# Expert outputs added onto the output tensor by indirect DMAs, expert weights split ahead in attention, rows loaded two blocks ahead

## The chip, the cores and the metric

The kernel runs on one core of a Trainium2 chip. The metric is the device time of one execution in microseconds (us): the median of three timed executions. A profiled execution gives the trace.

## The reference

One layer of a vision tower, all in fp32. 32 images of 3 x 96 x 96 become 36 patch embeddings each (768 x 256 weights, bias, position), with a class token and one more token in front: 38 tokens an image, 1216 tokens of 256 features. Then

```
h = h + attention(layernorm(h)) @ w_u + b_u      # 16 heads of 64, causal inside an image
x = layernorm(h)
p = softmax(x @ W_router)                        # 8 experts; the 2 largest, renormalised
y = sum over the 2 chosen experts e of
      p_e * ((silu(x @ W_gate[e] + b_gate[e]) * (x @ W_up[e] + b_up[e])) @ W_out[e] + b_out[e])
out = h + y                                      # (32, 38, 256)
```

## The kernel before

Every matmul with trained weights is done as three matmuls on values split into a high part (the value rounded to fp32r) and a low part (the rest). ScalarE (ACT) mostly writes the high parts, VectorE (DVE) or GpSimd (POOL) subtracts for the low parts. Each engine runs its own program in order; all order between engines is by semaphores.

**Start.** The images of the first group, the patch weights and the four attention weights (1 MB each) are loaded, `w_q` and `w_v` from SyncE (SP), `w_k` and `w_u` from ACT's queue, behind the position rows `pos` (three DMAs of 37 rows, three of one row).

**Attention.** The images go in 4 groups of 8 (`GROUPS`), each in sub-blocks of 114, 114 and 76 rows (`NS`). `turn_steps` writes out an order of steps by hand: 19 values of `t`, 12 score tiles (`S`), their softmax (`exp`), transposes (`PT`), values (`AV`), projection (`proj`), second layer norm, and the embedding and q/k of the following group. Every engine walks the same list and does its share. `FIRST` prepares group 0, `LOOP` runs three times, `LAST` has no following group. The routing of a group (`route`, `choose` in parts 0 to 5, `rank`, `place`) runs one turn later. `scatter` on POOL writes the normalised rows of a group with six indirect DMAs into `Xs` in DRAM, at a slot of the region of each of the two experts. `split` steps in `LAST` split the weights of experts 0 and 1.

**Between.** After the last group its routing is done, its rows are scattered, the experts' counts and first block numbers are put in `tab`, each engine reads the bounds into registers (`all_bounds`), and the unused tail of each region in `Xs` is zeroed (`clear_tails`). DVE also computes where each token's two results will lie in `Ys` (`posy_i`).

**Experts.** Each expert's rows are handled in blocks of 128, 23 blocks in this data, by loops over `at[e]` to `at[e+1]`. PE's order in a block `j`: gate and up matmuls, the transposes of the rows of block `j+1` (`rows`), the output matmuls of block `j-1` (`outputs`), the transposes of the hidden values of `j`. SP loads the rows of `j+1` into the single tile `xs` when those of `j` are transposed. DVE adds biases, forms `hid` and adds `b_out` (`add_bo`, into one tile `ysb`); ACT does silu and the high parts and stores `ysb` to `Ys`. The weights of experts 2 to 7 come into two raw buffers, are rounded by ACT and DVE at the end of an expert and split by POOL (`split_lo`, three 128x1024 subtractions) beside the blocks.

**End.** When `Ys` is filled, POOL gathers its rows with 12 indirect DMAs for each token's first expert (from the moment expert 6 is done) and 12 for the second; DVE multiplies by the routing weight and adds onto `H`, and SP stores 12 pieces of the output.

## Time and profile before

| | us |
|---|---|
| three timed executions | 519.24, 514.95, 514.77 |
| median | 514.95 |
| the profiled execution, whole | 519.46 |
| its span (first to last instruction) | 517.5 |

Busy in the span: PE (matmul) 424.4 us, 82%; PE's weight loads 371.5; DVE 278.2; ACT 206.6; POOL 168.1. The DMA engines moved 45.15 MB, 87 GB/s on average. The granted clock of TensorE was 0.928 of full speed on average. All durations below are of the profiled execution. A row of the timeline has start, duration, engine, line, operation, tiles and count; in brackets stands the idle time before it and what ended it. A row that ends in q after the engine (SPq, ACTq) is the issue of a DMA.

### The profile page before, as it was taken

To read this page: it belongs to the slowest core of one execution; us is meant where nothing else is said; L and a number is where in the kernel's file an instruction comes from. 1 tells how busy PE (TensorE), PEld (TensorE's weight loads), DVE (VectorE), ACT (ScalarE), POOL (GpSimd) and SP (SyncE) were. 2 spreads that over 40 slices of the span, in tenths; PEclk is the share of its full clock that TensorE was granted. 3 is DMA by queue.
4 is the path that set the end of the run, shared out by engine and by line. 5 is a ranking of instruction groups with operands and counts; after the bars stand their busy time and mean duration, and the time that the engine had idled before them with its cause. 6 is when DMAs were issued, how large, how long until landed. Compare 5 with 4: busy or idle time off the path is not lost.

```text
span 517.5 us, 10147 instructions
## 1 busy us (share of the span) xinstructions
PE 424.4 (82%) x3032; PEld 371.5 (72%) x3032; DVE 278.2 (54%) x842; ACT 206.6 (40%) x534; POOL 168.1 (32%) x153
## 2 busy tenths in 40 slices
PE   1559999999999999999999998416999998999400
PEld 1458888997889988898988888315787876788300
DVE  3373374741565722666523664462677775777432
ACT  0427663435752436753435555201334442442100
POOL 3033022200051200042100447153067194552874
PEclk9979999999999999999999997756999998999855
DMA  7970021000110000010600120157354565332334
GB/s 198 361 279 8 6 84 31 4 2 2 59 56 4 0 1 1 1 49 8 236 1 1 35 87 11 28 159 262 99 172 126 188 193 189 96 82 64 93 97 119
DMA packets 29969, 45.15 MB, mean 87 GB/s; under 512 B 6016, under 2 KB 21025, under 8 KB 29790
## 3 DMA queue, kind: packets, MB, share of 16 engines
q1 hardware_dynamic: 13654, 19.20, 11.3%
q0 software_dynamic: 7824, 15.21, 9.8%
q10 hardware_dynamic: 8456, 10.36, 6.6%
q8 instruction: 12, 0.20, 0.1%
q14 instruction: 23, 0.19, 0.1%
HBM read 32.48 MB, written 12.22 MB: 86 GB/s over the span
## 4 chain that ended last, share of the span: by engine, by line
PE 60%; issue 13%; DMA 8%; POOL 7%; DVE 6%; ACT 3%; SPq 1%; ACTq 1%; POOLq 0%; DVEq 0%
PE bank L909 13%; PE bank L911 11%; PE bank L910 11%; PE bank L995 8%; PE bank L1019 5%; POOL raws L736 5%; DMA pos<-in_L_tok_pos_emb_dram 4%; PE bank L1006 3%; DMA xs<-Xs 3%; PE bank L1147 2%; PE bank L990 2%; DVE hid L1494 1%; PE bank L1031 1%; PE bank L918 1%; PE bank L1123 1%
## 5 line engine op out<-in xcount | busy, mean ns | idle before, releaser
L659 POOL DMA_INDIRECT Xs<-xn,pos_i x30 | 33.8, 1127 | 124.9 <-DVE pos_i L1283 117.3
L1369 DVE TENSOR_REDUCE rowmax<-bank 114x4 f32<-114x456 f32 (+1 forms) x48 | 27.6, 576 | 55.6 <-PE bank L995 53.6
L822 ACT ACTIVATE PP<-bank,nmax 114x114 f32<-114x114 f32 (+1 forms) x192 | 50.5, 356 | 7.8 <-DVE nmax L1373 7.4
L995 PE MATMUL bank<-KT,QT 64*114 64x114 f32 (+1 forms) x384 | 45.8, 259 | 0.0
L995 PEld LDWEIGHTS bank<-KT,QT 64*114 64x114 f32 (+1 forms) x384 | 37.8, 165 | 10.7 <-issue 10.7
L1019 PE MATMUL bank<-V,PP 114*114 114x65 f32 (+1 forms) x384 | 41.3, 251 | 0.2 <-ACT PP L832 0.2
L1019 PEld LDWEIGHTS bank<-V,PP 114*114 114x114 f32 (+1 forms) x384 | 38.8, 171 | 0.3 <-ACT PP L832 0.3
L676 POOL TENSOR_TENSOR Wgl<-raws,Wgh 128x1024 fp32r<-128x1024 f32 x8 | 19.2, 2394 | 58.2 <-ACT Wgh L860 53.6
L736 POOL DMA_INDIRECT raws<-Ys,posy_i x24 | 28.8, 1202 | 16.5 <-issue 16.5
L811 ACT ACTIVATE V<-bank 114x512 f32<-114x512 f32 (+1 forms) x24 | 14.3, 597 | 47.5 <-PE bank L911 47.5
L832 ACT ACTIVATE PP<-bank 114x456 f32<-114x456 f32 (+1 forms) x48 | 24.4, 509 | 20.0 <-PE bank L1006 19.8
L909 PE MATMUL bank<-Wuh,OTh 128*114 128x256 f32 (+1 forms) x96 | 29.1, 303 | 1.9 <-DVE OTl L1207 1.9
L909 PE MATMUL bank<-Woh,hTh 128*128 (+1 forms) x96 | 29.1, 303 | 1.5 <-DVE hTl L1498 1.5
L877 ACT ACTIVATE hTh<-bank 128x512 fp32r<-128x512 f32 x23 | 13.8, 599 | 39.5 <-PE bank L1147 39.5
L911 PE MATMUL bank<-Wuh,OTl 128*114 128x256 f32 (+1 forms) x96 | 28.5, 297 | 0.0
L910 PE MATMUL bank<-Wul,OTh 128*114 128x256 f32 (+1 forms) x96 | 28.5, 297 | 0.0
L686 POOL TENSOR_TENSOR rstd<-veps,minus_half 114x1 f32<-114x1 f32 (+1 forms) x12 | 7.6, 631 | 64.4 <-DVE veps L1305 64.4
L873 ACT ACTIVATE gact<-gsum 128x512 f32<-128x512 f32 x23 | 14.4, 627 | 33.4 <-DVE gsum L1489 33.4
L910 PE MATMUL bank<-Wol,hTh 128*128 (+1 forms) x96 | 27.2, 283 | 0.0
L911 PE MATMUL bank<-Woh,hTl 128*128 (+1 forms) x96 | 27.2, 283 | 0.0
L918 PE MATMUL bank<-ident,Xr 112*128 112x112 f32 x72 | 12.9, 301 | 15.4 <-DVE Xr L1295 9.5
L1006 PE MATMUL bank<-ident,PP 114*114 114x114 f32 (+1 forms) x192 | 25.3, 254 | 0.0
(201 smaller groups left out, 1264.0 us busy)
## 6 DMA issues: line engine op xcount, KB each, us to landing
Ys<-zero SPq DMA_DIRECT2D x1, 3584.0 KB, 20.6
X<-in_x_dram SPq DMA_DIRECT2D x24, 144.0 KB
raws<-in_L_ffn_W_gate_dram POOLq DMA_DIRECT2D x6, 512.0 KB, 4.4
raws<-in_L_ffn_W_up_dram POOLq DMA_DIRECT2D x6, 512.0 KB, 5.1
raws<-in_L_ffn_W_out_dram POOLq DMA_DIRECT2D x6, 512.0 KB, 6.5
Ys<-ysb ACTq DMA_DIRECT2D x24, 128.0 KB, 1.7
xs<-Xs SPq DMA_DIRECT2D x23, 128.0 KB, 2.1
bgu<-in_L_ffn_b_gate_dram ACTq DMA_DIRECT2D x6, 256.0 KB, 3.9
```

The source lines that it names most:

```text
L659: pool.indirect_dma_start(out=Xs, out_offset=bass.IndirectOffsetOnAxis(ap=pos_i[0:NS[s], k, s:s + 1], axis=0), in_=xn2[0:NS[s], s, :], in_ ...
L676: pool.tensor_tensor(lo, raw[k][:, j * 1024:(j + 1) * 1024], hi.bitcast(F32), ALU.subtract).then_inc(s_wlo, 1)
L736: pool.indirect_dma_start(out=gath[k][0:n, b, :], out_offset=None, in_=Ys, in_offset=bass.IndirectOffsetOnAxis(ap=posy_i[0:n, b // NSUB, k ...
L822: ins = act.activation(Pr[0:n, r, h * n:(h + 1) * n], T.bank_of(("S", i))[0:n, h * n:(h + 1) * n], ACT.Exp, bias=nmax[0:n, r, h:h + 1], sc ...
L832: act.activation(PT[0:n, r, 0:4 * n], T.bank_of(use)[0:n, 0:4 * n], ACT.Copy).then_inc(s_tpact, 1)
L909: pe.matmul(dst, a_hi, b_hi, start=first, stop=False)
L910: pe.matmul(dst, a_hi, b_lo, start=False, stop=False)
L911: return pe.matmul(dst, a_lo, b_hi, start=False, stop=last)
L995: ins = pe.matmul(dst[0:n, h * n:(h + 1) * n], QT[r, half * 4 + h, t], KT[r, half * 4 + h, t], start=False, stop=(h == 3))
L1006: ins = pe.transpose(T.bank_of(use)[0:n, h * n:(h + 1) * n], Pr[0:n, r, h * n:(h + 1) * n], ident[0:n, 0:n])
L1019: ins = pe.matmul(T.bank_of(use)[0:n, h * (HD + 1):(h + 1) * (HD + 1)], PT[0:n, r, h * n:(h + 1) * n], V[0:n, s, (half * 4 + h) * 2 + par, :],
L1369: dve.tensor_reduce(rowmax[0:n, r, :], T.bank_of(use)[0:n, 0:4 * n].rearrange("p (h k) -> p h k", h=4), AX.X, ALU.max).then_inc(s_rm, 1)
```

## The change

1. **Output.** `Ys`, the gathers, the final additions and `posy_i` are gone. When a sub-block's attention is projected, SP stores `h` to the output at once (`store_rows`), so `H` holds two groups only. Each scattered row carries, behind its 256 features, the 8 routing weights and its token number (`ROW` = 272 floats). In the expert phase DVE multiplies `hid` and `b_out` by the row's weight. POOL adds each block onto the output with an indirect DMA that accumulates (`scatter_add`); each one waits until the one before has landed. `ysb` is a ring of 4 tiles, which POOL copies to `res` first.
2. **Padding.** `clear_tails` is gone. `fill` writes all of `Xs` (8 x 1408 rows of 1088 B, 12.3 MB) once, from ACT's queue after `FIRST`; padding rows carry token numbers out of range, which the indirect DMA skips. The scatters of later turns wait for it.
3. **Weights.** Those of experts 2 to 7 are split during the three `LOOP` turns in 36 pieces of 128x512: SP loads a piece, ACT rounds it, DVE subtracts, SP stores both parts to `WS` in DRAM. The expert phase loads split weights (3 MB an expert) three experts ahead into three buffers, expert 2 from SP, 3 to 7 from ACT's queue at the end of experts 0 to 4.
4. **Rows.** SP loads the rows of a block into `xr`, two tiles, up to two blocks ahead, together with their weights and token numbers (`iw`, 64 B a row). ACT copies `xr` to `xs` (`take_rows`).
5. **Start.** The four attention weights are all issued by SP; the position rows and the bias rows go in DMAs of 32 rows and a rest.
6. **Routing.** `choose` has five parts, all ahead of `place`; part 5 is gone.

```
+PIECE_AT = (0, 1, 7, 8, 9, 10, 13, 14, 15, 16, 17, 18)
...
+                if t in PIECE_AT and following:
+                    add("piece", PIECE_AT.index(t))
...
+        def fill(eng):
+            eng.wait_ge(s_dset, NDSET)
+            eng.wait_ge(s_iota, 2)
+            eng.dma_start(Xs[0:EXPERTS * REGION, :].rearrange("(b p) e -> p b e", p=P),
+                          pads[:].rearrange("p (b e) -> p b e", b=1).broadcast_to([P, EXPERTS * REGION // P, ROW])
+                          ).then_inc(s_fill, 16)
...
+        def load_weights(eng, e):
+            k = e % 3
+            for i, done in enumerate((s_wg[k], s_wp[k])):
+                eng.dma_start(Wgp[k][:, :, i * 1024:(i + 1) * 1024].bitcast(F32),
+                              WS[e, :, :, i * 1024:(i + 1) * 1024].rearrange("a p n -> p a n")).then_inc(done, 16)
+            eng.dma_start(Wo[:, e, :, :].bitcast(F32), WS[e, :, :, 2048:3072].rearrange("a p n -> p a n")).then_inc(s_wo[k], 16)
...
-            load_w(sp, 0)
-            load_w(sp, 2)
+            for n in range(4):
+                load_w(sp, n)
...
+            def piece(g, t):
+                n = g * PIECES + t
+                store_piece(sp, n)
+                if n + 2 < (GROUPS - 1) * PIECES:
+                    if n:
+                        sp.wait_ge(s_pst[(n - 1) % RING], (n - 1) // RING * 16 + 16)
+                    load_piece(sp, n + 2)
...
                 with sp.Fori(at[e], at[e + 1]) as j:
-                    sp.wait_ge(s_bT, j + 1)
-                    sp.dma_start(xs[:], Xs[bass.ds(row, P), :]).then_inc(s_xs, 16)
+                    wait_first(sp, s_xs, j * 16 + 16)
+                    wait_first(sp, s_xc, j + 1)
+                    sp.dma_start(xr_of(j), Xs[bass.ds(row, P), 0:EMB]).then_inc(s_xs, 16)
+                    sp.wait_ge(s_iw, j * 16 + 16)
+                    sp.dma_start(iw[:, bass.ds(j + 1, 1), :].rearrange("p a n -> p (a n)"),
+                                 Xs[bass.ds(row, P), EMB:ROW]).then_inc(s_iw, 16)
...
+            def scatter_add(c, k, earlier):
+                j = (c + even).with_bounds(min_val=0, max_val=MAXBLOCKS)
+                wait_first(pool, s_iw, j * 16 + 16)
+                pool.tensor_copy(idx[k][:], iw[:, bass.ds(j, 1), EXPERTS:EXPERTS + 1].rearrange("p a n -> p (a n)")
+                                 .bitcast(U32)).then_inc(s_idx, 1)
+                wait_first(pool, s_ysb, j + 1)
+                pool.tensor_copy(res[k][:], ring(j)).then_inc(s_res, 1)
+                wait_first(pool, s_idx, c + 1)
+                wait_first(pool, s_res, c + 1 + NRING)
+                if earlier is not None:
+                    wait_first(pool, s_sct[1 - k], earlier)
+                pool.indirect_dma_start(out=outd, out_offset=bass.IndirectOffsetOnAxis(ap=idx[k][:, 0:1], axis=0),
+                                        in_=res[k][:], in_offset=None, bounds_check=TOKENS - 1, oob_is_err=False,
+                                        compute_op=ALU.add).then_inc(s_sct[k], 16)
...
+            with pool.Fori(1, pairs) as p:
+                scatter_add(2 * p, 0, p * 16)
+                scatter_add(2 * p + 1, 1, p * 16 + 16)
...
             def add_bo(j, e):
                 dve.wait_ge(s_y, j + 1)
-                dve.wait_ge(s_yst, j * 16 + 1)
-                dve.tensor_tensor(ysb[:], bank[4][:, 0:EMB],
-                                  bo[:, bass.ds(e, 1), :].rearrange("p a n -> p (a n)"), ALU.add).then_inc(s_ysb, 1)
+                dve.wait_ge(s_res, j + 1)
...
+                dve.scalar_tensor_tensor(out=ysb[:, bass.ds(j % NRING, 1), :].rearrange("p a n -> p (a n)"),
```

## Rows read from the trace of the kernel before

**Rows 1.** The page, part 2: busy tenths and clock in 40 slices
```profile
PE   1559999999999999999999998416999998999400
PEclk9979999999999999999999997756999998999855
```
**Rows 2.** Busy time by stage (us, then each engine, clock, DMA share, GB/s)
```profile
125.00:198.00 73.00, 71.38 (x582) 64.06 (x581) 37.83 (x143) 36.04 (x110) 12.23 (x15) 1.00 0.07 21
486.00:517.50 31.50, 0.00 (x0) 0.00 (x0) 10.84 (x25) 0.00 (x0) 20.29 (x17) 0.52 0.38 104
```
**Rows 3.** The end: timeline of DVE and POOL; page, part 5; chain, last piece
```profile
485.66 0.42 DVE L1484 TENSOR_TENSOR ysb<-bank,bo 128x256 f32<-128x256 f32 x1 [2.10 <-DMA Ys<-ysb]
476.83 1.16 POOL L736 DMA_INDIRECT raws<-Ys,posy_i  x1 [0.30 <-issue]
L736 POOL DMA_INDIRECT raws<-Ys,posy_i x24 | 28.8, 1202 | 16.5 <-issue 16.5
510.04 3.81 DMA raws<-Ys,posy_i
```
**Rows 4.** The page, part 6: DMA issues, KB each, median us to landing
```profile
Ys<-zero SPq DMA_DIRECT2D x1, 3584.0 KB, 20.6
raws<-in_L_ffn_W_gate_dram POOLq DMA_DIRECT2D x6, 512.0 KB, 4.4
xs<-Xs SPq DMA_DIRECT2D x23, 128.0 KB, 2.1
...
Xs<-xn,pos_i POOLq DMA_INDIRECT x30, 3.4
raws<-Ys,posy_i POOLq DMA_INDIRECT x24, 3.8
```
**Rows 5.** Timeline of PE: transposes of the hidden values, once a block (23)
```profile
360.93 0.66 PE L1147 MATMUL bank<-ident,hid 128*128 128x128 f32 x4 [0.58 <-DVE hid L1494]
...
398.80 0.66 PE L1147 MATMUL bank<-ident,hid 128*128 128x128 f32 x4
403.85 0.66 PE L1147 MATMUL bank<-ident,hid 128*128 128x128 f32 x4
...
481.55 0.66 PE L1147 MATMUL bank<-ident,hid 128*128 128x128 f32 x4
```
**Rows 6.** Timeline of DVE (two blocks) and of POOL (one weight split)
```profile
392.11 1.47 DVE L1494 TENSOR_TENSOR hid<-gact,usum 128x512 f32<-128x512 f32 x1 [0.19 <-ACT gact L873]
403.11 0.69 DVE L1494 TENSOR_TENSOR hid<-gact,usum 128x512 f32<-128x512 f32 x1
392.99 2.83 POOL L676 TENSOR_TENSOR Wpl<-raws,Wph 128x1024 fp32r<-128x1024 f32 x1
```
**Rows 7.** The chain that ended last: two loads of rows in the expert phase
```profile
359.10 6.02 DMA xs<-Xs
423.73 7.59 DMA xs<-Xs
```
**Rows 8.** Busy time by stretch, columns as in rows 2
```profile
26.00:30.00 4.00, 4.00 (x33) 4.00 (x32) 3.74 (x7) 0.00 (x0) 0.91 (x1) 1.00 1.06 379
356.00:358.00 2.00, 2.00 (x6) 1.53 (x6) 0.00 (x0) 0.00 (x0) 0.82 (x2) 0.55 1.06 375
```
**Rows 9.** Timeline of the start: ACT's queue, ACT, PE, DVE; the chain's DMA
```profile
7.22 5.42 ACTq L553 DMA_DIRECT2D KT<-in_L_attn_w_k_dram  x1
16.26 0.32 ACT L791 ACTIVATE pTh<-bank 128x144 fp32r<-128x144 f32 x1 [14.17 <-issue]
21.23 0.56 PE L909 MATMUL bank<-Wth,pTh 128*114 128x256 f32 x1 [1.49 <-DVE pTl L1337]
26.02 0.42 DVE L1329 TENSOR_TENSOR pos<-pos 114x256 f32<-114x256 f32 x1 [3.98 <-DMA pos<-in_L_tok_pos_emb_dram]
6.00 20.00 DMA pos<-in_L_tok_pos_emb_dram
```
**Rows 10.** The page, part 5: copies and additions, mean ns of one
```profile
L877 ACT ACTIVATE hTh<-bank 128x512 fp32r<-128x512 f32 x23 | 13.8, 599 | 39.5 <-PE bank L1147 39.5
```

More of the change, by code:

```diff
@@ L134, in vit_tower @@
         X = a("X", [P, CHANNELS, HALF])
-        tok_W_raw = a("tok_W_raw", [P, CK * EMB])[:]
+        spare = ExitStack()
+        tok_W_raw = sb("tok_W_raw", [P, CK * EMB], F32, spare)[:]
+        spare.close()
+        pieces = a("pieces", [P, RING, 2 * PIECE])
+        his = [pieces[:, i, 0:PIECE] for i in range(RING)]
+        los = [pieces[:, i, PIECE:2 * PIECE] for i in range(RING)]
         pos = a("pos", [BM, EMB])
@@ L184, in vit_tower @@
         hTh, hTl = (sb(n, [P, MK * P], F32R) for n in ("hTh", "hTl"))
-        ysb = sb("ysb", [P, EMB])
-        ty = sb("ty", [P, GROUPS, 2, NSUB, EXPERTS])
+        ysb = sb("ysb", [P, NRING, EMB])
+        iw = sb("iw", [P, MAXBLOCKS + 1, ROW - EMB])
+        res = [sb(f"res{i}", [P, EMB]) for i in range(2)]
+        idx = [sb(f"idx{i}", [P, 1], U32) for i in range(2)]
         st8 = sb("st8", [P, EXPERTS, EXPERTS])
         nbc = sb("nbc", [P, EXPERTS, MAXNB])
-        gath = [r.rearrange("p (b e) -> p b e", e=EMB) for r in raw]
         bank = [ctx.enter_context(nc.psum_tensor(f"bank{i}", [P, 512], F32)) for i in range(8)]
@@ new lines, in _ @@
+            sp.wait_ge(s_wtlo, 2)
+            for n in range(2):
+                load_piece(sp, n)
+            sp.sem_inc(s_filled, 1)
+            for g in range(GROUPS - 1):
+                piece(g, 0)
+                if g == 1:
+                    sp.wait_ge(s_fill, 16)
+                    sp.sem_inc(s_filled, GROUPS)
+                piece(g, 1)
+                if g:
+                    sp.wait_ge(s_acc0, 48 * g)
+                sp.sem_inc(s_hfree, 1)
+                if g < GROUPS - 2:
+                    sp.wait_ge(s_xr, (g + 1) * CHANNELS + CHANNELS)
+                    load_x(g + 2)
+                piece(g, 2)
+                piece(g, 3)
+                store_rows(LOOP, g, 0)
+                piece(g, 4)
+                piece(g, 5)
+                if g == GROUPS - 2:
+                    sp.wait_ge(s_mm, LOOP.before(g, "mm") + LOOP.mm.index(("emb", NSUB - 1)) + 1)
+                    load_expert(sp, 0, 0, s_raw)
+                    load_expert(sp, 1, 1, s_raw)
+                piece(g, 6)
+                store_rows(LOOP, g, 1)
+                for t in range(7, 11):
+                    piece(g, t)
+                store_rows(LOOP, g, 2)
+                piece(g, 11)
@@ L592, in _ @@
                 load_bias(sp, e, e)
+            for done in s_pst:
+                sp.wait_ge(done, 16 * (GROUPS - 1) * PIECES // RING)
+            sp.wait_ge(s_wlo, 6)
+            load_weights(sp, 2)
+            for i in range(1, NSUB):
+                store_rows(LAST, GROUPS - 1, i)
             sp.wait_ge(s_mmdve, END["dve"])
@@ L653, in scatter @@
             def scatter(turn):
+                wait_first(pool, s_filled, turn + 1)
                 for k in range(2):
@@ L847, in _ @@
             turn(FIRST, -1)
+            fill(act)
             with act.Fori(0, GROUPS - 1) as g:
@@ L1230, in step @@
                         wait_first(dve, s_ro, done[0])
-                h = [hot[:, bass.ds(turn, 1), k].rearrange("p a s e -> p (a s) e") for k in range(2)]
+                h = [hot[:, k] for k in range(2)]
                 if part == 0:
@@ L1256, in choose @@
                 if part == 4:
[L1257 to L1258 removed]
+                    step(dve.scalar_tensor_tensor(out=sm[:], in0=tpr[:, :, 0], scalar=1e-8, in1=tpr[:, :, 1],
+                                                  op0=ALU.add, op1=ALU.add))
                     step(dve.reciprocal(ri[:], sm[:]))
[L1260 to L1265 removed]
+                    step(dve.tensor_tensor(weights, pr[:], bc3(ri[:]), ALU.mult), False)
+                    step(dve.tensor_copy(row_ids, idu[:]), False)
+                    step(dve.tensor_scalar(idu[:], idu[:], live_ids[:, 0:1], None, ALU.add))
             def place(turn, src, final=False):
@@ L1426, in _ @@
             turn(LAST, GROUPS - 1)
-            for part in range(4):
+            for part in range(5):
                 choose(GROUPS, part)
```

361 lines of the change are left out of this document (181 added, 180 removed).

## The prediction

> **What bounds the kernel now.** I read the page's slices first: PE is busy nine tenths or more through attention and through the expert blocks, with a dip between them and an empty end [rows 1]. The busy time by stage sharpens this. In one turn of attention PE works 71.38 of 73.00 us, ACT 36 and DVE 38, and the DMA engines are all but idle [rows 2]. So attention is bound by PE, and half of ACT, half of DVE and nearly all DMA time is free there. From 486.0 to 517.5 PE does nothing [rows 2]. The chain of waits says who owns that stretch: POOL issues 24 gathers, 1.2 us each with 0.30 between them, and the last lands 3.81 us after its issue began [rows 3]. In the expert phase the chain is PE's own, and the timeline of the hidden transposes gives its beat: 5.05 us a block where nothing disturbs it (398.80 to 403.85), and 120.6 us from the first to the last of 23, which is 22 intervals [rows 5]. Undisturbed they would take 22 x 5.05 = 111.1. The missing 9.5 us have two causes. Where POOL splits weights, DVE's `hid` takes 1.47 instead of 0.69 us [rows 6] and PE's transposes wait for it. And two loads of rows took 6.02 and 7.59 us [rows 7] against a median of 2.1 [rows 4], while weights were being loaded at 375 GB/s [rows 8]; PE then waited, with a lower clock behind the second one.
>
> **The change part by part.** The sum is made against the profiled execution's 519.46 us (span 517.5, 1.96 around it).
>
> *The end.* Now it runs from the last `ysb` addition at 485.66 to 517.5, 31.8 us [rows 3]. It becomes that addition (0.42), POOL's copy to `res` (not in the trace; bounds 0.35 and 0.7 from two-input operations of twice the size on DVE, 0.69, and of four times the size on POOL, 2.83 [rows 6]; I take 0.7), and one accumulating indirect DMA. That DMA isn't in the trace either. It can't be cheaper than the plain indirect scatter of rows, 3.4 from issue to landing. At most it is a gather and then a scatter, 3.8 + 3.4 = 7.2 [rows 4]. It is one DMA with one issue (1.1 us of the 3.4), and its reads and writes of 128 rows overlap, so it is nearer the scatter: I take 4.4. With the 0.3 between two issues the period of one addition behind another is **4.7 us** (bounds 3.7 and 7.5). The end is then 0.42 + 0.7 + 4.7 = 5.8, and the saving 31.8 - 5.8 = **-26.0**. The 12 stores of output rows move into attention, on SP's queue, where DMA is idle.
>
> *The expert blocks.* POOL's 18 subtractions of up to 2.83 us [rows 6], ACT's 12 and DVE's 6 roundings go, and rows are loaded two blocks (10 us) ahead, more than the longest load seen, 7.59. That returns the 9.5 us. New in a block are ACT's copy of `xs` (half the width of the 599 ns copy [rows 10]; ACT is idle two thirds of a block), the multiplications folded into additions that DVE did anyway, and POOL's copy, which can hold up `hid` as the subtractions did, by less than 0.7 us and only if it falls beside it. I take +1 for all 23 blocks (0 to +10). Together **-8.5**.
>
> *The start.* ACT's queue spends 7.22 to 16.26 on issuing two 1 MB loads before ACT's first copy at 16.26; the embedding starts at 21.23, and its first addition waits for `pos`, three DMAs that took until 26.0 [rows 9]. With the loads on SP, ACT can start some 7 us sooner; the images' own arrival then paces it. A DMA of 37 rows took 20.00 us where 128 rows of the same length take 2.1 [rows 4, 9]. The row shows it; the Trainium skill (DMA: Bandwidth & Descriptors, how many engines a DMA uses) has the reason that fits: it takes the largest number up to 16 that divides the rows, which is 1 for 37 and 16 for 32. I take **-5.5** (0 to -9): DVE's first layer norm then waits for the rounding of `w_q`, whose 1 MB is still among the first 5 MB to arrive, 14 us at 379 GB/s [rows 8].
>
> *Attention.* Each turn gets 12 pieces: on ACT a 128x512 copy, 0.6 us [rows 10], so 7.2; on DVE a 128x512 subtraction, 0.69 [rows 6], so 8.3, less the part 5 of `choose`. ACT goes to 43 and DVE to 45 of 73 us. Their idle time covers it; what can leak is order, since both engines are in line and PE waits for their softmax. I take +1 a turn, **+3** in all (0 to +15). DMA: 36 pieces x 768 KB = 28 MB over 219 us is 130 GB/s, and the fill's 12.3 MB takes 33 us at the 379 GB/s of rows 8, until about a third into the second turn even if shared. A piece is in time if its buffer's store (about 4.4) and its load (under 4.4 [rows 4]) fit in the two steps of 3.8 us (73 / 19) between its order and its use, with about a step over.
>
> *Between.* `clear_tails` goes from SP's queue ahead of the first rows (-1), and the copy to `xs` comes (+0.4 and a semaphore); part 4 of `choose` moves ahead of `place`, beside PE's rank matmuls. **0** (-2 to +2).
>
> The sum: -26.0 - 8.5 - 5.5 + 3 + 0 = -37.0, 482.5 us.
>
> *The chain of additions.* Each waits for the one before, so POOL now has a beat of 4.7 against PE's 5.05. That is nearly no slack. What disturbs it is known: a load that met 3 MB of weights landed after 6 to 7.6 us, when the weights were through [rows 7, 8]. The new kernel loads 3 MB five times in this phase, at 375 GB/s 8.3 us each. An addition issued inside one lands at its end; with the one in flight at the start unharmed (on average 2.2 us left), it loses 8.3 + 1.5 - 2.2 - 4.7 = 2.9, call it 3.2. The chain then takes 23 x 4.7 + 5 x 3.2 = 124.1 from the first real block, against 22 x 5.05 + 4.7 = 115.8: **+8.3**. The lag is under two blocks, so the ring of 4 keeps DVE and PE from waiting. 482.5 + 8.3 = 490.8.
>
> The median of the timed runs lies 4.5 below the profiled execution (514.95 against 519.46). I take the same off: **486**.
>
> **The rivals.**
> (a) *The additions hide.* Then the five loads cost the chain nothing: 478. For it speaks that only two of 23 row loads came so late [rows 7]. The Trainium skill (DMA: Bandwidth & Descriptors, arbitration) says the DMA engines alternate between queues packet by packet, by which a small DMA would be delayed a little, not to the end of the load; rows 7 show the delay to the end, so I hold this the less likely.
> (b) *POOL becomes the bound.* With a period p over 5.05 the chain is 23p and PE waits once the ring is full. At p = 6 it is 138 + 5 x 3.2 = 154, 38 over 115.8 without PE gaining: 516; at p = 5.4 it is 502. I call 497 to 509 this case.
> (c) *Slower than before.* The same mechanism at the upper bound: p = 7.5, 172.5 us, 56.7 over, 482.5 + 56.7 - 4.5 = 535, without the loads. It decides from p = (115.8 + 37) / 23 = 6.6. Against it: two full DMAs in series would be needed for a single one.
> (d) *Attention gives it back.* The fill's descriptors (11264 rows, three times those of the `Ys` fill) hold ACT's queue while they drain, as the 5.42 us issue did [rows 9], or the pieces come late behind the fill. 20 us of fill less some cover: 500.
> (e) *Rows are not two ahead in fact.* SP's next load waits for the one before to land; inside an 8.3 us load two in a row would slip by one block. PE stalls a few us: 490, inside the forecast.
>
> **How the numbers follow.** A measurement of this kernel tells about 1% from no change (5 us). Forecast, with (e), 480 to 497: 0.48. (a), 471 to 480: 0.2. (b) up to 509: 0.12. (d), 495 to 509: 0.07. Between 510 and 520: 0.04. (c), above 520: 0.09. The range 473 to 508 leaves out (c), the middle, and a sliver of (a) and (b). Faster by over 1% is 0.87, within it 0.04, slower 0.09.
>
> **What would show it.** In the new profile PE's hidden transposes should come every 5.05 to 5.15 us with no waits for `hid` beyond 0.7; DMA from issue to landing of the accumulating DMA about 4.4 at the median and 7 to 9 in five places; POOL's last additions trailing the last `ysb` by one to three periods; the first embedding matmul near 15 to 16; a turn of attention at 73 to 75. Wrong it would be if the accumulating DMA takes over 5 us at the median, which moves everything by 23 times the excess over 5.05, or if ACT shows a long issue after `FIRST`.

## The result and the profile after

| | before | after |
|---|---|---|
| median of the timed runs, us | 515.93 | 539.22 |
| range | 514.77 to 519.24 | 534.68 to 543.91 |
| the profiled execution, whole / span | 519.46 / 517.5 | 537.2 / 535.3 |

The ratio after to before is 1.040, 95% interval 1.033 to 1.046; here and in the experiments ratios leave out executions in a slower state of the chip (here the one of 543.91 us), which the medians include. The kernel became slower by 4%, where 486 us was forecast. The prediction was wrong, also in sign.

One point splits both traces well: the first score tile of `LAST`, at 268.1 before and 293.7 after. Up to it the kernel lost 25.6 us (forecast: 2.5 gained). From it to the end it went from 249.4 to 241.6 and gained 7.8 (forecast: 26.2 gained).

**The turns.** The busy time of each engine in the three turns, from the first score tile of a turn to that of the next. The row of before is in [rows 2]. Columns: stretch, its length, busy time of PE, PEld, DVE, ACT, POOL (with counts), the granted clock, the DMA share, GB/s.

```profile
42.50:125.80 83.30, 75.61 (x581) 67.25 (x580) 44.93 (x154) 42.67 (x122) 12.83 (x15) 0.94 0.84 274
125.80:211.90 86.10, 78.81 (x581) 69.77 (x580) 44.64 (x154) 42.65 (x122) 12.50 (x15) 0.90 0.41 132
211.90:293.70 81.80, 74.20 (x582) 65.93 (x580) 44.53 (x154) 42.68 (x122) 12.52 (x15) 0.96 0.48 160
```

The turns take 83.3, 86.1 and 81.8 us instead of 73.0. ACT and DVE have the 7 us of added work that was forecast (42.7 and 44.9, half idle still). PE has the same 581 matmuls, yet is busy 3 to 7 us longer, at a granted clock below 1, and idle for 7 to 8 us instead of 1.6 [rows 2]. Over the three turns that is 14.5 us more of busy time and 17.7 of idle time, together the 32.2 lost. The waits of all the execution say at which line DVE and PE stood still, and the timeline of the third turn's last steps shows what stood behind it (ACT, then DVE, then PE).

```profile
DVE pieces L1436 <- ACT pieces L910: 36.8, 25, 3.2
...
ACT pieces L910 <- DMA pieces<-in_L_ffn_W_out_dram: 4.5, 4, 1.6
ACT pieces L910 <- DMA pieces<-in_L_ffn_W_up_dram: 4.1, 3, 1.9
...
PE bank L1058 <- DVE xn L1536: 12.7, 8, 2.9
```

```profile
276.59 0.42 ACT L935 ACTIVATE KT<-bank 128x304 f32<-128x304 f32 x1 [0.38 <-PE bank L1030]
278.90 0.63 ACT L910 ACTIVATE pieces<-pieces 128x512 fp32r<-128x512 f32 x1 [1.88 <-DMA pieces<-in_L_ffn_W_up_dram]
280.97 0.42 ACT L935 ACTIVATE QT<-bank 128x304 f32<-128x304 f32 x1 [1.45 <-PE bank L1030]
281.54 0.63 ACT L910 ACTIVATE pieces<-pieces 128x512 fp32r<-128x512 f32 x1
```

```profile
276.92 0.15 DVE L1541 COPY LG<-bank 114x8 f32<-114x8 f32 x1
279.63 0.69 DVE L1436 TENSOR_TENSOR pieces<-pieces 128x512 fp32r<-128x512 f32 x1 [2.56 <-ACT pieces L910]
282.20 0.69 DVE L1436 TENSOR_TENSOR pieces<-pieces 128x512 fp32r<-128x512 f32 x1 [1.88 <-ACT pieces L910]
282.81 0.41 DVE L1528 TENSOR_TENSOR H<-bank,H 76x256 f32 x1
```

```profile
285.52 0.35 PE L1058 MATMUL bank<-ident,xn 76*128 76x76 f32 x2 [2.90 <-DVE xn L1536]
```

DVE waited 36.8 us at its subtractions for ACT's rounding. At 282.81 it comes to the addition onto `H` for which the second layer norm, PE's `x2T` and then the routing wait. ACT's second piece in these rows stood behind `QT`, which waited for PE. PE in turn stood still for 2.90 us until the norm (`xn`) behind DVE's piece was there; in all it waited 12.7 us for this norm, where the kernel before waited 5.7.

**The blocks and the end.** The answers to [rows 5], [rows 3] and [rows 4]: PE's first and last hidden transposes, the last `ysb`, POOL's additions beside a weight load and at the end, and the issues (columns: DMA, queue, count, KB, median us to landing).

```profile
385.32 0.66 PE L1267 MATMUL bank<-ident,hid 128*128 128x128 f32 x4 [0.98 <-DVE hid L1607]
...
505.75 0.44 PE L1267 MATMUL bank<-ident,hid 128*128 128x128 f32 x2
...
510.97 0.48 DVE L1593 SCALAR_TENSOR_TENSOR ysb<-bo,iw,bank 128x256 f32 x1 [3.21 <-PE bank L1030]
```

```profile
464.72 1.57 POOL L848 DMA_INDIRECT out_dram<-res,idx  x1 [2.38 <-DMA out_dram<-res,idx]
...
474.85 1.57 POOL L848 DMA_INDIRECT out_dram<-res,idx  x1 [7.51 <-DMA out_dram<-res,idx]
...
523.11 1.57 POOL L848 DMA_INDIRECT out_dram<-res,idx  x1 [2.53 <-DMA out_dram<-res,idx]
...
527.59 1.57 POOL L848 DMA_INDIRECT out_dram<-res,idx  x1 [2.38 <-DMA out_dram<-res,idx]
```

```profile
Wgp<-WS ACTq DMA_DIRECT2D x10, 1024.0 KB, 9.0
Wo<-WS ACTq DMA_DIRECT2D x5, 1024.0 KB, 13.1
...
out_dram<-res,idx POOLq DMA_INDIRECT x24, 3.8
```

The 22 intervals between hidden transposes take 120.4 us, as before (120.6). An undisturbed one is 5.31 instead of 5.05; three near weight loads are 6.2 to 7.0, together 4.1 over it, and in these PE waited 4.1 us for the copy of rows that came late. From the last `ysb` to the end of the span there are 24.3 us instead of 31.8, since one addition is in flight and four are still to come. Alone, an addition lands in 3.8 us with a period of some 4.6. Eight of the 24 took 5.6 to 10.3, together 32 us over 3.8. Most of that lies beside weight loads, but not all: the addition of 5.9 at 421.86 has its like in the run without late weights (5.9), and the one of 5.6 at 479.44 was issued after the last weights had landed (476.8); in both places bias rows were being loaded. From 398.28 on, the chain that ended last is a chain of additions, each issued when the one before has landed, so in this stretch PE's blocks have slack. One piece of it is this one (start, duration, what); the longest has 10.32:

```profile
464.72 9.26 DMA out_dram<-res,idx
```

### The profile page after: what moved, and what is told of

Read it like the earlier page. It is cut to its first block, busy times and chain, and to the rows that moved or that the text cites. A ratio compares the mean times of both kernels' runs of the same rounds, so it can differ in the third digit from the quotient of the medians.

```text
span 535.3 us, 10754 instructions
## 1 busy us (share of the span) xinstructions
PE 438.8 (82%) x3032; PEld 381.1 (71%) x3032; DVE 281.2 (53%) x835; ACT 224.6 (42%) x582; POOL 134.5 (25%) x168
## 4 chain that ended last, share of the span: by engine, by line
PE 41%; DMA 22%; issue 20%; DVE 8%; ACT 3%; POOL 2%; DVEq 1%; POOLq 1%; SPq 1%; ACTq 0%
DMA out_dram<-res,idx 21%; PE bank L1028 9%; PE bank L1029 7%; PE bank L1030 7%; PE bank L1114 6%; PE bank L1138 4%; PE bank L1125 2%; DMA X<-in_x_dram 2%; PE bank L1109 1%; PE bank L1150 1%; DVE xn L1536 1%; DVE rowmax L1493 1%; DVEq L565 1%; POOL rstd L812 1%; ACT PP L950 1%
## 5 line engine op out<-in xcount | busy, mean ns | idle before, releaser
L848 POOL DMA_INDIRECT out_dram<-res,idx x24 | 38.5, 1605 | 83.8 <-DMA out_dram<-res,idx 58.1
L1436 DVE TENSOR_TENSOR pieces<-pieces 128x512 fp32r<-128x512 f32 x36 | 25.4, 705 | 36.8 <-ACT pieces L910 36.8
L1138 PE MATMUL bank<-V,PP 114*114 114x65 f32 (+1 forms) x384 | 42.4, 256 | 0.0
L1138 PEld LDWEIGHTS bank<-V,PP 114*114 114x114 f32 (+1 forms) x384 | 40.2, 176 | 0.0
L1028 PE MATMUL bank<-Wgp,bTh 128*128 128x512 f32 x92 | 38.7, 420 | 1.0 <-DVE bTl L1585 1.0
L1030 PE MATMUL bank<-Wgp,bTl 128*128 128x512 f32 x92 | 36.8, 400 | 0.0
L1029 PE MATMUL bank<-Wgp,bTh 128*128 128x512 f32 x92 | 36.7, 399 | 0.0
L1028 PE MATMUL bank<-Wo,hTh 128*128 (+1 forms) x96 | 29.6, 309 | 1.5 <-DVE hTl L1613 1.5
L1028 PE MATMUL bank<-Wvh,xTh 128*114 128x512 f32 (+1 forms) x48 | 23.5, 490 | 5.2 <-DVE LG L1541 4.6
L1029 PE MATMUL bank<-Wo,hTh 128*128 (+1 forms) x96 | 27.7, 289 | 0.0
L1030 PE MATMUL bank<-Wo,hTl 128*128 (+1 forms) x96 | 27.6, 288 | 0.0
## 6 DMA issues: line engine op xcount, KB each, us to landing
Wo<-WS ACTq DMA_DIRECT2D x5, 1024.0 KB, 13.1
```

The lines of the kernel that those rows point to most:

```text
L848: pool.indirect_dma_start(out=outd, out_offset=bass.IndirectOffsetOnAxis(ap=idx[k][:, 0:1], axis=0), in_=res[k][:], in_offset=None, bounds ...
L1028: pe.matmul(dst, a_hi, b_hi, start=first, stop=False)
L1029: pe.matmul(dst, a_hi, b_lo, start=False, stop=False)
L1030: return pe.matmul(dst, a_lo, b_hi, start=False, stop=last)
L1138: ins = pe.matmul(T.bank_of(use)[0:n, h * (HD + 1):(h + 1) * (HD + 1)], PT[0:n, r, h * n:(h + 1) * n], V[0:n, s, (half * 4 + h) * 2 + par, :],
L1436: dve.tensor_tensor(los[i % RING].bitcast(F32R), los[i % RING], his[i % RING], ALU.subtract).then_inc(s_plo, 1)
```

## The experiments: attention

Every run is given as its median and its ratio to the kernel before, measured on the same chip (there 517.4 to 518.1 us); the interval is of 95%. "Rest" is the time from `LAST`'s first score tile to the end of the span, 249.4 before and 241.6 after, in which a change in the turns doesn't show.

**No pieces.** 

> Leaves out the splitting of the weights of experts 2 to 7 in attention: no piece is loaded, rounded, subtracted or stored; experts 2 to 7 use the split weights of expert 0, written to DRAM once in the last turn and loaded three experts ahead with the same bytes and at the same places as before. The trace of the changed kernel has turns of 83.3, 86.1 and 82.1 us against 73.0 before. Theory A, the pieces lengthen the turns: turns of 73 to 74.5, attention 27 to 32 us shorter, the whole about 507 to 512. Rival B, the fill of 12 MB, the stores of output rows or the routing order lengthen them: turns stay over 80 and the whole over 530. The expert phase should not change under either (22 intervals in 120.4, 25 us from the last ysb to the end).

```
-PIECE_AT = (0, 1, 7, 8, 9, 10, 13, 14, 15, 16, 17, 18)
+PIECE_AT = ()
...
+sp.dma_start(WS[2, ...], Wgp[0], Wo[:, 0])     # once, in LAST
-... load_weights(e) from WS[e]
+... load_weights(e) from WS[2]
```

Measured: 507.6 us, 0.982 (0.979 to 0.985), turns of 73.2, 73.5, 73.3. The pieces cost all that the turns lost. The fill of 12 MB, the stores of rows and the new routing order cost 0.2 to 0.5 a turn.

**Pieces early.** 

> Everything is computed; only the steps at which the 12 pieces of a turn are handled move from 0, 1, 7 to 10, 13 to 18 to 0, 1, 2, 4, 5, 7 to 13, out of the short steps at the turn's end. Theory A, pieces in steps of 2 us stand in line on ACT and DVE until their own load has landed (a ring of three buffers, about 2.9 us a piece) and hold up the norms and score tiles behind them: turns fall from 83 to 75 to 78, the whole by 15 to 24 us to 515 to 524. Rival B, the pieces cost by the sum of their work, wherever they stand: turns stay at 81 to 86, the whole within 5 us of 539. Rival C, they now collide with the routing in steps 0 to 5: the first half of a turn grows by what the second half gives back.

```
-PIECE_AT = (0, 1, 7, 8, 9, 10, 13, 14, 15, 16, 17, 18)
+PIECE_AT = (0, 1, 2, 4, 5, 7, 8, 9, 10, 11, 12, 13)
```

Measured: 543.6 us, 1.049 (1.041 to 1.056), turns of 84.0, 80.3, 89.5. The loss moved: the 12th score tile came 8.7, 4.1 and 5.7 us late, where the changed kernel had 0.9, 4.3 and 1.2, and in the third turn another 11 us were lost behind that tile. Rival C holds in part. Neither of the two placements hid this form of the work.

**The work without its DMAs, and a longer ring.** 

> The 36 roundings on ACT and 36 subtractions on DVE stay at their steps but wait for no DMA: they work again and again on three tiles loaded once, and nothing is stored; experts 2 to 7 use the split weights of expert 0, written to DRAM once, as in the run without pieces. Turns of attention were 83.3, 86.1, 81.7 us with the pieces and 73.2 to 73.4 without. Theory A, the turns grow because ACT and DVE stand in line at a piece whose load hasn't landed: turns of 73.5 to 76 here, the whole 508 to 516. Rival B, the work itself, 1.3 us a piece in line on two engines at steps that have no slack, is what costs: turns of 79 or more, the whole over 525.

```
-wait_first(act, s_pr[i % RING], g * (PIECES // RING * 16) + i // RING * 16 + 16)
+act.wait_ge(s_pr[i % RING], 16)
+wait_first(act, s_plo, g * PIECES + max(i - 2, 0))
```

> Everything is computed; the ring of piece buffers has four tiles instead of three, and each piece is loaded three ahead instead of two. A buffer's cycle (store 3.0, load 3.6, rounding 0.64, subtraction 0.69, issues about 0.5) is 8.4 us: 2.8 a piece with three buffers, 2.1 with four, against steps of 2.0 us at the turn's end. Theory A (waiting for loads): the six pieces at the end lose 0.1 us each instead of 0.8 and more, turns fall to 74.5 to 78, the whole by 15 to 25 us, 514 to 524. Rival B (the work): turns stay within 1.5 us of 83.3, 86.1, 81.7.

```
-RING = 3        # load n + 2 in piece n
+RING = 4        # load n + 3 in piece n
```

Measured: 540.7 us, 1.045 (1.037 to 1.054), and 538.2, 1.040 (1.032 to 1.048). The two give the same turns, 81.5, 86.1, 81.5. Theory A falls in both: in the second ACT's 8.6 us of waiting for loads is gone, and nothing came back. (The first makes ACT wait for the subtraction two pieces back, as the cut shows; its trace has no time spent in that wait.) DVE's wait is the same in both kernels (first the work alone, then the ring of four; total, times, longest):

```profile
DVE pieces L1439 <- ACT pieces L913: 36.2, 24, 3.6
```

```profile
DVE pieces L1436 <- ACT pieces L910: 36.2, 24, 3.6
```

**Each engine's half alone.** 

> Of the pieces only the 36 roundings on ACT (0.64 us each, 7.7 us a turn) stay at their steps, on tiles loaded once; no subtraction, no DMA of pieces; experts 2 to 7 use the weights of expert 0. With both engines' work the turns were 81.6, 86.1, 81.5, with none 73.2 to 73.4. Theory A, the two engines lie one behind the other in the chain of a score tile, so each piece costs the sum of its two times where it stands in that chain: half of the loss here, turns of 76 to 79. Rival B, one engine alone is the bound at these steps, ACT: turns of 80 or more here and 75 or less with DVE's part alone. Rival C, the bound is DVE, or it is DVE's wait for ACT at each piece that costs: turns of 75 or less here.

> Of the pieces only the 36 subtractions on DVE (0.69 us each, 8.3 us a turn) stay, without a wait for ACT, on tiles loaded once; experts 2 to 7 use the weights of expert 0. Theory A (both engines in one chain): turns of 76 to 79. Rival B (ACT is the bound): 75 or less. Rival C, DVE alone is the bound: 80 or more. If both single runs stay at 75 or less, the loss is neither's work but DVE's wait for ACT at each piece, which ties the two queues together.

```
# ACT alone                         # DVE alone
 if kind == "piece": ACT rounds     -if kind == "piece": ACT rounds
-if kind == "piece": DVE subtracts   if kind == "piece": DVE subtracts, no wait for s_phi
```

Measured: 510.3 us, 0.987 (0.982 to 0.991), and 516.2, 0.999 (0.995 to 1.003). First ACT's second turn, then DVE's first and second:

```profile
118.00:192.00 74.00, 71.75 (x582) 64.13 (x580) 37.41 (x142) 41.95 (x122) 12.29 (x15) 1.00 0.08 25
```

```profile
42.80:117.20 74.40, 71.65 (x582) 64.14 (x580) 44.12 (x154) 36.19 (x110) 12.98 (x15) 1.00 0.57 180
117.20:193.80 76.60, 73.11 (x582) 65.60 (x580) 44.73 (x154) 36.32 (x110) 12.48 (x15) 0.98 0.08 25
```

Each half alone hides nearly as forecast: +0.5 and +1.2 to 3.1 a turn over those without pieces. Their sum is 1.7 to 3.6; together they cost 8.2 to 12.6.

**Both halves, untied.** 

> Both halves of the pieces' work stay at their steps (36 roundings on ACT, 36 subtractions on DVE), each on tiles of its own, loaded once, and DVE doesn't wait for ACT; no DMA of pieces; experts 2 to 7 use the weights of expert 0. With the wait the turns were 81.6, 86.1, 81.5; ACT's half alone gave 73.8 to 74.0, DVE's alone 74.3 to 76.6. Theory A, the wait ties the two queues: turns of 74.5 to 77.5, the whole 511 to 519. Rival B, it is the sum of the work, once over a threshold of slack: turns of 79 or more, the whole over 525.

```
-dve.wait_ge(s_phi, g * PIECES + i + 1)
-dve.tensor_tensor(los[i % RING], los[i % RING], his[i % RING], ALU.subtract)
+dve.tensor_tensor(los[i % RING], los[i % RING], los[(i + 1) % RING], ALU.subtract)   # no tile shared with ACT
+wait_first(act, s_phi, g * PIECES + max(i - 2, 0))     # ACT and DVE: each waits only for its own pieces
```

Measured: 517.7 us, 1.001 (0.998 to 1.004), turns of 74.8, 79.8, 75.1. The first and second:

```profile
41.90:116.70 74.80, 71.77 (x581) 64.10 (x580) 44.24 (x154) 42.16 (x122) 12.74 (x15) 1.00 0.57 179
116.70:196.50 79.80, 76.48 (x582) 67.92 (x580) 44.50 (x154) 42.19 (x122) 12.92 (x15) 0.94 0.08 24
```

Two turns are in Theory A's range: the same work as in the run of 540.7, without DVE's wait. PE's wait for the second layer norm is back at 5.8 us in all. The middle turn is 2.3 us over it. There PE was idle for 0.44 and then 0.59 us of two stretches of 2 us, after which the granted clock was 0.50, the 1.2 GHz level, for some 7 us and, 24 us later, for some 3 us more. The first turn had nearly the same wait there (0.8 us for the patches' low part, where the middle one had 1.0) without a fall. The two low stretches together go with 4.7 us more of PE's busy time, and which turn has them isn't settled.

**Lagged.** 

> Everything is computed. The subtraction of a piece stands one or more steps behind its rounding in the lists (rounding at 0, 1, 6 to 13, 15, 17, subtraction at 1, 6 to 14, 16, 18), the ring has four tiles, and the raw weights of experts 0 and 1 are loaded at the end of the third turn. Theory A (the tie of the queues): when DVE comes to a subtraction the rounding is long done; turns of 75 to 78, the whole 517 to 525. Rival B (the sum of the work): turns of 80 or more, the whole over 530. Rival C, ACT now stands at a piece whose load is late, since a buffer is held a step longer (10.4 us a cycle over four tiles, 2.6 a piece): turns of 78 to 81 with ACT waiting for pieces.

```
-RING = 3, PIECE_AT = (0, 1, 7, 8, 9, 10, 13, 14, 15, 16, 17, 18)
+RING = 4
+HI_AT = (0, 1, 6, 7, 8, 9, 10, 11, 12, 13, 15, 17)        # ACT
+LO_AT = (1, 6, 7, 8, 9, 10, 11, 12, 13, 14, 16, 18)       # DVE
```

Measured: 515.0 us, 0.992 (0.989 to 0.995), 4.6% below the changed one's ratio. The edit does more than lag: it thins the pieces out at the turn's end (three roundings and four subtractions from step 13 on instead of six each) and moves the load of the raw weights of experts 0 and 1 to the end of the third turn. That the tie is the cause rests on the untied run, whose steps are the changed kernel's; this one shows that the full kernel gets the time back. Its profiled execution, its slowest (524.7 us), had turns of 75.5, 80.4 and 80.4 at granted clocks of 1.00, 0.94 and 0.94, so two of three are over Theory A's range by a fall of the clock. The same attention in the later run with early output weights has turns of 75.5, 75.7, 75.6 without a fall and these waits, so ACT's waits for DMA, more than in the changed kernel, cost little when DVE isn't tied to them:

```profile
ACT pieces L916 <- DMA pieces<-in_L_ffn_W_out_dram: 9.5, 2, 7.7
DVE pieces L1442 <- ACT pieces L916: 6.1, 6, 1.3
```

## The experiments: blocks and additions

**No late weights.** 

> Leaves out the five weight loads of 3 MB in the expert phase: experts 3 to 7 are computed with the weights of experts 0 to 2. Theory A, the chain of additions is long because the additions issued beside a weight load land late: every addition lands in 3.5 to 4.2 us, the period is 4.5 to 4.8 all through, the stretch from the last ysb to the end falls from 25.3 to 5 to 8 us and the whole to about 519. Rival B, POOL's own copies, its waits for row numbers and the issue set the period: the stretch stays over 15 us and the whole over 529. If the loads also hold up the rows, the long block intervals of 6.2 to 6.9 us go as well and another 5 us with them.

```
-if e + 3 < EXPERTS:
-    load_weights(act, e + 3)
```

Measured: 517.7 us, 1.000 (0.997 to 1.002); rest 223.2, so 18.4 us less. Theory A: additions land in 3.8 us in the middle, only one over 4; the end is 11.1 us after the last `ysb` (505.87 to 517.0), more than the 5 to 8 expected. Of it, 3.2 us pass until the addition before has landed and the last can be issued (509.10), and 7.9 from there to the end of the span. The long intervals are gone too (116.3 us for the 22).

**Plain writes.** 

> The indirect DMAs of the expert phase write their rows over the output instead of adding to it (nothing else changes, so the attention part and the first expert's part of a row are lost). Theory A, accumulation itself costs something: an undisturbed DMA takes 3.0 to 3.4 us instead of 3.8 and its period falls from 4.6 to about 4.0, the stretch after the last ysb from 25 to 12 to 18 us, the whole by 8 to 12 us. Rival B, it costs what a plain indirect write costs: the same 3.8 us, the same 25 us, the whole within 3 us of 539.

```
-indirect_dma_start(..., compute_op=ALU.add)
+indirect_dma_start(...)
```

Measured: 518.1 us, 1.003 (0.999 to 1.006), rest 223.5. That is twice the expected gain and as much as the loads' absence gave. Queue 0 and the issues, first of after, then of this kernel:

```profile
q0 software_dynamic: 6384, 5.95, 6.0%
...
out_dram<-res,idx POOLq DMA_INDIRECT x24, 3.8
```

```profile
q0 software_dynamic: 4080, 5.95, 3.8%
...
out_dram<-res,idx POOLq DMA_INDIRECT x24, 2.8
```

The same bytes take 2304 packets fewer, 96 for each DMA. The medians of 3.8 and 2.8 are over all 24; away from loads (the last seven) a plain write takes 2.4, so it lands 1.4 us earlier alone, and beside loads the longest takes 7.0 instead of 10.3. The time lost over the DMA's own 2.4 is still some 30 us, nearly the 32 of the additions. So loads delay a plain write about as much in sum; what the plain write gains is its own shorter time, which leaves the chain more slack in each block (a period of some 3.5 us against 4.6, with a block every 5.3) to catch up. The Trainium skill (Collectives: The Full Stack, the bandwidth ceiling: the fold count) says of the adding step of a ReduceScatter that it puts two read descriptors for each chunk on one ring, where a copy puts one. The packet counts agree in direction; that it is the same mechanism no run here shows.

**Two chains.** 

> The additions of even blocks go onto a second tensor, those of odd blocks onto the output, and each waits only for the one two before it (the two are not summed, so half of the experts' part is missing); the rows after attention are stored to both. Same additions, same weight loads beside them. Theory A, the length is that of a chain in which each addition waits for the landing of the last, 30 us over its undisturbed length: with two in flight a landing of 8 to 10 us beside a load holds up nobody, the stretch after the last ysb falls from 25 to 4 to 8 us, the whole by 15 to 20 us to 519 to 524. Rival B, the weight loads slow the DMA engines for both alike and POOL's issue: landings grow to 12 us or more, the stretch stays over 14 us, the whole over 529.

```
-wait_first(pool, s_sct[1 - k], earlier)
-indirect_dma_start(out=outd, ...)
+wait_first(pool, s_sct[k], (c - k) * 8)
+indirect_dma_start(out=outd if k else YS, ...)
```

Measured: 525.5 us, 1.016 (1.010 to 1.022), rest 226.8. Landings on the output's chain still reach 9.1 us, but 9.9 us after the last `ysb` all is over (4 to 8 were expected, and 519 to 524 for the whole). What makes the length is that each addition waits for the one before. An order by experts (a token is only once among an expert's rows) would allow two at a time onto the output itself; it wasn't tried.

**Smaller packets.** 

> Everything is computed; the split weights lie in DRAM in runs of 1 KB instead of 4 KB (2 KB for the stores of pieces), so that each load of weights goes in packets of 1 KB at most; each such DMA is cut in two, high and low part. Theory A, a DMA engine takes packets of its queues in turn and each small packet of an addition waits for one 4 KB packet of weights: the additions beside a weight load take 5 to 6.5 us a period instead of 8.6 to 11.2, the stretch after the last ysb falls from 25 to 6 to 14 us, the whole by 8 to 18 us. Rival B, an addition waits until the load is through, whatever its packets: periods of 8 to 11 us stay and so do the 25 us. Rival C, smaller packets make the loads slower (over 12 us for 3 MB) and everything beside them late for longer: the whole over 540.

```
-WS (EXPERTS, 2, P, 3 * 1024)
+WS (EXPERTS, 2, P, 12, 256 + 16)      # rows of 1 KB; each DMA in two
```

Measured: 554.2 us, 1.070 (1.067 to 1.073). Rival C had the sign, but for another reason: ACT's issue of an expert's six DMAs took 7.0 us the first time and 4.5 to 8.6 in all five, with the copies of the rows behind it (ACT's timeline of the first, and PE's waits):

```profile
404.44 2.85 ACTq L545 DMA_DIRECT2D Wgp<-WS  x4
407.31 4.14 ACTq L545 DMA_DIRECT2D Wo<-WS  x2
411.84 0.42 ACT L996 ACTIVATE xs<-xr 128x256 f32 x1 [6.95 <-issue]
```

```profile
PE bank L1247 <- ACT xs L996: 23.3, 5, 6.7
```

Blocks of 9 to 13 us beside these issues left the additions free time, so their end says nothing; the longest landed after 7.3 us.

**Spread loads.** 

> Everything is computed; the 3 MB of an expert are loaded in two halves, one at the end of an expert and one after the first block of the next, so there are ten bursts of about 4.1 us instead of five of 8.3. Theory A, what an addition loses goes by the bytes that are loaded beside it: five lost 6.6 us each, so ten lose about 3 each, the sum stays near 30 us and the stretch after the last ysb at 19 to 25 us, the whole within 6 us of 539. Rival B, what it loses goes by the burst, and a short burst hides in the 0.7 us of slack and the ring: losses under 1.5 each, the stretch 6 to 14 us, the whole 10 to 19 us lower. The rows of a block come in time under both, if a burst of 4 us is short enough: block intervals over 6 us are gone, 3 to 4 us.

```
 act_block(at[e])
+half_weights(act, e + 2, 1)
 with act.Fori(at[e] + 1, at[e + 1]) ...
-load_weights(act, e + 3)
+half_weights(act, e + 3, 0)
```

Measured: 536.4 us, 1.039 (1.035 to 1.042), rest 242.9, 26.4 us after the last `ysb`. Theory A: what the additions lose goes by the bytes, not by the burst (31 us over 3.8 in all, 32 in the changed kernel). The stretch is over the 19 to 25 expected, and against the expectation one block interval of 7.1 us stayed.

**Both causes away, and plain products.** 

> Leaves out both the pieces in attention and the five late loads of weights: experts 1 to 7 are computed with the weights of experts 0 to 2, and those of 2 are expert 0's. Theory, the two losses are separate and all there is: 31.6 us for the pieces and about 18 for the loads (by the spans 28.8 and 18.3), so the whole is 487 to 491, near the 486 that the prediction gave. Rival, without the late loads the attention rows or the scatter show another wait that the backlog hid: over 495.

> The kernel without pieces and without late weight loads (whole 490.0, a block every 5.29 us), and DVE's hid and ysb as plain two-input operations without the row's routing weight, which is left out. Theory A, the folded multiplication makes the block longer, by the operation (0.75 against 0.69) and by a gap of 0.16 between usum and hid: a block every 5.05 to 5.12 us, the whole 484 to 486.5. Rival B, the longer block is ACT's copy of the rows or DVE's other waits: 5.25 or more, the whole over 488.5.

```
-scalar_tensor_tensor(out=hid, in0=gact, scalar=iw[...], in1=usum, op0=mult, op1=mult)
+tensor_tensor(hid, gact, usum, mult)
```

Measured: 490.0 us, 0.948 (0.944 to 0.951), and 486.7, 0.940 (0.937 to 0.943). The two losses are separate. That the times come near the 486 of the forecast is chance: the prediction's own sum without its 3 for the pieces and its 8.3 for the loads is 475. The second run takes the weight out of `ysb` as well as out of `hid`. Of DVE in one block, first with the row's weight and then without:

```profile
429.21 0.69 DVE L1601 TENSOR_TENSOR usum<-bank,bgu 128x512 f32<-128x512 f32 x1 [0.69 <-PE bank L1027]
430.06 0.75 DVE L1604 SCALAR_TENSOR_TENSOR hid<-gact,iw,usum 128x512 f32<-128x512 f32 x1 [0.16 <-DVE usum L1601]
```

```profile
430.10 0.69 DVE L1598 TENSOR_TENSOR usum<-bank,bgu 128x512 f32<-128x512 f32 x1 [0.71 <-PE bank L1027]
430.82 0.69 DVE L1601 TENSOR_TENSOR hid<-gact,usum 128x512 f32<-128x512 f32 x1
```

From the start of `usum` to the end of `hid` it is 1.60 against 1.41 us, and PE's transposes wait for it: 22 intervals take 116.3 against 112.2, 5.29 against 5.10 each.

**Towards a faster kernel.** 

> As the lagged kernel, and the output weights of experts 3 to 7 (5 of the 15 MB of late loads) are loaded by SP in the stretch between attention and the first block. Theory A, what the additions lose goes by the bytes loaded beside them: 30 us of lost landing time become 20, of which 14 fit into the slack of the blocks; the stretch after the last ysb falls from 25 to 13 to 18 us, the whole 6 to 12 us below the lagged kernel. Rival B, the 5 MB delay the scatter and the first rows by as much (13 us at 375 GB/s): first hidden transposes 5 to 13 us later and no gain. Rival C, the number of bursts counts, not the bytes: no change in the stretch.

```
+for e in range(3, EXPERTS):
+    load_wo(sp, e)              # before the bounds are read
```

> Everything is computed; as the lagged kernel with early output weights (513.1), and the remaining 2 MB of an expert come in two loads of 1 MB, one at the end of an expert, one after the first block of the next. Theory A, what the additions lose goes by the bytes: as in the spread run before (-2 us), 510 to 514, the stretch after the last ysb within 3 us of the 18 it is there. Rival B, a burst of 1 MB (2.8 us) costs one addition less than the slack of a block plus the ring gives back: landings of 5 to 6.6 us at most, the stretch 5 to 10 us, the whole 500 to 506.

> Everything is computed; as the lagged kernel with early output weights, with the split weights in DRAM in runs of 2 KB instead of 4 KB, each DMA cut in two. Theory A, each small packet of an addition waits for a packet of the weights: the longest landings fall from 8.5 to 9.9 us to 6.5 to 8 us, the whole by 3 to 6 us if ACT's issue stays under 3 us for an expert. Rival B, the delay is the load's rest: the longest landings stay at 8.5 to 10 us. Rival C, ACT's issue grows to 4 us and more, blocks of 6 to 8 us come back, and the whole is 515 or more.

Measured: 513.1 us, 0.992 (0.989 to 0.995); 511.0, 0.985 (0.982 to 0.989); 513.3, 0.987 (0.982 to 0.993). Early output weights missed the expectation: the stretch after the last `ysb` is 22.1 us, not 13 to 18 (nor the 18 that the next run's expectation takes for it). The first block starts 96.8 us after `LAST`'s first tile instead of 91.6 in the changed kernel, Rival B's 5 us, and the rest is 240.8, 0.8 less. With rows of 2 KB the longest landings were 8.7, 8.3 and 7.5, against 9.9, 8.8 and 8.5 with 4 KB, and the issue on ACT grew from 0.9 to 1.9 to 2.9 us a load. The additions over 4.2 us lost 25.8 in sum, with 4 KB rows 26.3: the longest got shorter, others longer, and no gain is left. The spread version is in its Theory A's range (510 to 514) and beats both kernels, the one before by 1.5%.

## Why the prediction was wrong

The profiled executions, by the terms of the sum (us):

| term | forecast | measured | miss |
|---|---|---|---|
| start, to the first score tile | -5.5 | -6.5 | -1.0 |
| attention, three turns | +3 | +32.2 | +29.2 |
| `LAST` and between, to the first hidden transposes | 0 | -1.2 | -1.2 |
| the 22 intervals of blocks | -8.5 | -0.2 | +8.3 |
| end and lag of the additions | -26.0 + 8.3 | -6.4 | +11.3 |

The sum of the misses is 46.6. Another 6.5 comes from the step to the median: 4.5 was taken off, and the median lay 2.0 above the profiled execution (on it, without the execution of 543.91). The last two rows belong together: from 398.28 on the additions alone carry the chain, so what PE's blocks lose there isn't time on top of theirs.

- **Attention: the step that failed first.** "Their idle time covers it; what can leak is order" named the risk and priced it at +1 a turn. The price of each half was about right (+0.5 on ACT, +1.2 to 3.1 on DVE). What was left out is the semaphore between them: DVE waits in line at a piece until ACT has passed its own queue up to the same piece, ACT's queue waits for PE's `QT` and `KT`, and PE waits for the layer norm behind DVE's piece. Taken away with the steps left as they are, two of three turns fall to 75. By the list, the wait was to be seen: the change adds it, and the steps 13 to 18 hold six pieces. The working also took 3.8 us a step where these take some 2.3 (PE's work of the six ran from 178.0 to 191.7 in the trace before), and a store and a load of 4.4 each don't fit in its two steps of 3.8; but the loads' lateness that this suggested cost nothing (the ring of four).
- **Clock.** Not foreseen, and 14.5 of the 32.2 us. Behind PE's idle time came stretches at the 1.2 GHz level (granted 0.94, 0.90 and 0.96 of full speed over the turns), so that PE was busy 3 to 7 us longer for the same matmuls.
- **Rival (d), attention gives it back,** named the right part, with 0.07 and at most 509 us, but both its mechanisms are refuted: with the fill and without pieces the first turn is 73.2, and pieces that waited for no DMA cost as much.
- **Blocks.** "The multiplications folded into additions that DVE did anyway" was costed, with two copies, at +1 for all blocks. The folded form alone costs 4.1 (5.29 against 5.10 each), as `hid` is on PE's path. The rest, 4.1, is what late rows leave beside weight loads (116.3 against 120.4): the lead of two blocks didn't keep the three long intervals away, which is rival (e).
- **The additions.** Alone they are close to the forecast: 3.8 from issue to landing (4.4 taken), a period of 4.6 (4.7), never the bound by themselves, so rivals (b) and (c) are out, though the time lies where (c) had it, above 520. The term that failed is 5 x 3.2. A load was taken as 8.3 us with one addition lengthened by it; the last of its three DMAs landed 13.1 us after its issue, one to two additions met it, and the excess was 32, twice as much (some 28 without the two beside bias rows). Of the miss of 11.3, 6.0 is what the loads took beyond the 8.3; the other 5.3 is there without them, since the end after the last `ysb` is then 11.1 us and not 5.8. So "the lag is under two blocks" failed as well: four to five additions were left at the end. Rival (a), that they hide, is out too. "An addition issued inside one lands at its end" isn't what the trace shows either: the one issued at 464.72 landed at 474.0, with the load's parts landing at 468.2, 472.6 and 476.8. And of [rows 7] only the first load ended with the weights: in the last 4 us of the second one the DMA share was 0.55 and then 0.20, and bias rows landed with it. The longest landings got shorter with the load's rows (8.5 to 9.9 us at 4 KB, 7.5 to 8.7 at 2 KB, 7.3 at most at 1 KB), but the sum of the excess didn't from 4 to 2 KB (26.3 and 25.8), and at 1 KB the slow issue had stretched the load. The Trainium skill (DMA: Bandwidth & Descriptors, arbitration) has the engines take turns between queues, packet by packet. The landing ahead of the load's end agrees with that; a delay for each packet in between isn't shown, and the mechanism of the delay stays open.
- **What was right:** the start (6.5 us, 5.5 forecast, though the first embedding matmul came at 17.20 and not at 15 to 16), that gathers and final additions can go, and that undisturbed additions keep up with PE's beat. The end's saving with nothing in the way is 20.7 us (31.8 to 11.1), not 26.0. With both losses taken away the kernel is at 490.0, with plain products at 486.7.

Open are what decides in which turns the clock falls, what sets the delay of an addition beside a load, and whether additions of one expert could overlap.

## What to carry to other kernels

Work that is handed from one in-order engine to another at the same step of a list ties their queues: each alone may hide in idle time, while together they cost their neighbours' waits too. Let the second engine's part lag a step or more behind the first's. A chain of small DMAs, each waiting for the one before, is priced by what it meets and not by what it takes alone: count its members beside every bulk load, and add up the excess.

## What the runs showed of the hardware

- One turn of the untied run had some 10 us at 1.2 GHz in two stretches behind PE's short waits and was 4.7 to 5.0 us longer than its neighbours; the turn before, with nearly the same waits, had none. The lagged lists had such turns of 80.4 us twice in one execution and none in another (75.5 to 75.7).
- An accumulating indirect DMA of 128 rows of 1 KB took 3.8 us alone against 2.4 for a plain one, its issue on POOL 1.57 against 0.98; beside a 3 MB load up to 10.3 against 7.0.
- The issue of a DMA held its engine longer with more and shorter rows: an expert's weights took ACT 1.4 to 1.9 us in 4 KB rows (three DMAs), and 4.5 to 8.6 in 1 KB rows (six).
